# The measure table of a ProbSparse attention kernel built during the score pass; its search results spread by matrix products; one gather for two heads

### What does this kernel compute?

```python
# x: [2, 16384, 1024]; 16 heads of 64; u = 50 sampled keys
Q = (x @ Wq.T + bq)...; K = (x @ Wk.T + bk)...; V = (x @ Wv.T + bv)...
K_samp = K[:, :, idx_k, :]
scores = jnp.einsum('bhld,bhud->bhlu', Q, K_samp) * scale
M = scores.max(-1) - scores.mean(-1)
_, top_idx = jax.lax.top_k(M, u)                       # 50 tokens of each head
Q_top = jnp.take_along_axis(Q, top_idx[..., None], axis=2)
attn = jax.nn.softmax(jnp.einsum('bhud,bhld->bhul', Q_top, K) * scale, axis=-1)
ctx_top = jnp.einsum('bhul,bhld->bhud', attn, V)
ctx = jnp.broadcast_to(V.mean(axis=2, keepdims=True), (Bv, H, Lv, dk))
ctx = ctx.at[bidx, hidx, top_idx].set(ctx_top)
# ctx @ Wo.T + bo, then x = x + layernorm(layernorm(x) -> attention)
# then the layer with four experts (argmax routing, gelu, Wo), x = x + layernorm(...)
```

### Which lines change?

The layout of W is made in the score pass. The measures of eight tiles go to a 128 x 128 tile M8 (16 heads x 8 tiles); TensorE transposes it in one instruction, and ScalarE copies it to 128 columns of W, which is now allocated from the start. Partition h*8+s then holds the tiles whose number is s modulo 8, so the token number of a place is 8c - 7(c mod 128) + 128s, worked out on VectorE. The sixteen transposes, the four copies and the 16 DMAs of the search stage are gone. The winners' places are spread to 128 partitions by a product with a repeated identity, a mask and a sum instead of 8 DMAs, and the token numbers by a masked product instead of a transpose and 8 DMAs. Two heads lie 56 rows apart, so 8 gathers of 112 rows replace 16 of 50; the inverse roots are taken in four groups of two pairs instead of two of four. The search stage converts 6 pieces of w1 instead of 10, and the attention pass 20 instead of 16. The buffers of normalised tiles are 6 instead of 8.

```diff
...
@@ -128,11 +130,11 @@
     wk_n = sbuf(st_w, "wk_n_s", [128, 8, D], BF16)
     bq_sb = sbuf(st_w, "bq_sb_s", [1, D], BF16)
     st_m = contextlib.ExitStack()
-    M_tm = sbuf(st_m, "M_tm_s", [128, H * 128], F32)
+    W = sbuf(st_m, "W_s", [128, 2048], F32)
     w1_sem = [sem("w1_sem0"), sem("w1_sem1")]
-    W1A, W1B = 6, 16
+    W1A, W1B = 6, 12
     def w1_piece(e, i):
...
@@ -143,7 +145,7 @@
-    XB, XL, XT = 12, 8, 4
+    XB, XL, XT = 12, 6, 4
     pha = contextlib.ExitStack()
     wkT = sbuf(pha, "wkT_s", [128, 8, D], BF16)
     wq_n = sbuf(pha, "wq_n_s", [128, 8, D], BF16)
@@ -166,6 +168,7 @@
     st1 = [sbuf(pha, f"st1_{i}_s", [128, 12], F32) for i in range(4)]
     ve4 = sbuf(pha, "ve4_s", [128, 4], F32)
     mtmp = sbuf(pha, "mtmp_s", [128, 2, 8], F32)
+    M8 = [sbuf(pha, f"M8_{i}_s", [128, 128], F32) for i in range(2)]
     ps_T = [psum(pha, f"ps_xT{i}", [128, D], BF16) for i in range(2)]
     ps_sc = [psum(pha, f"ps_sc{i}", [128, 2, 512], F32) for i in range(2)]
     ps_k = [psum(pha, f"ps_k{i}", [128, 512], F32) for i in range(2)]
...
@@ -267,7 +273,7 @@
                     load(t + XB + 2)
             for i in range(XT):
                 e.wait_ge(a_xw[i], 16 * (NTL // XT))
-            e.wait_ge(a_sp_ld, 48)
+            e.wait_ge(a_sp_ld, 64)
         @blk.scalar
         def _(e):
@@ -292,10 +298,17 @@
                          scale=rs0[0:U, 0:1]).then_inc(a_sx, 1)
             for t in range(3):
                 normalise(t)
+            def measure_out(i):
+                e.wait_ge(a_mt, i + 1)
+                e.activation(W[:, i*128:(i+1)*128], ps_k[i % 2][:, 0:128], AF.Copy).then_inc(a_mc, 1)
             for t in range(NTL):
                 copy_out(t)
                 if t + 3 < NTL:
                     normalise(t + 3)
+                if t % 8 == 3 and t > 8:
+                    measure_out(t // 8 - 1)
+            measure_out(15)
         @blk.tensor
         def _(e):
@@ -349,10 +362,20 @@
             transposes(0)
             e.wait_ge(a_gc, 9)
+            def measure(i):
+                if i >= 2:
+                    e.wait_ge(a_mc, i - 1)
+                e.wait_ge(a_m, 8 * i + 8)
+                e.transpose(ps_k[i % 2][:, 0:128], M8[i % 2][:, :], idf32[:, :]).then_inc(a_mt, 1)
+            e.wait_ge(a_sp_ld, 64)
             for t in range(NTL):
                 if t + 1 < NTL:
                     transposes(t + 1)
                 scores(t)
+                if t % 8 == 1 and t > 8:
+                    measure(t // 8 - 1)
+            measure(15)
         @blk.vector
...
@@ -413,12 +436,15 @@
                 bank = ps_sc[t % 2][:, :, 0:408].rearrange("p h (x c) -> p h x c", c=51)
                 ch.add(e.reduce_max(mtmp[:, :, :], bank[:, :, :, 0:50], axis=AX.X))
                 e.wait_ge(vch.sem, ch.n)
-                e.tensor_tensor(M_tm.ap().rearrange("p (a x j) -> p a x j", a=2, x=8)[:, :, :, t],
+                if t % 8 == 0 and t >= 16:
+                    e.wait_ge(a_mt, t // 8 - 1)
+                e.tensor_tensor(M8[t // 8 % 2].ap().rearrange("p (a x s) -> p a x s", a=2, x=8)[:, :, :, t % 8],
                                 mtmp[:, :, :], bank[:, :, :, 50], ALU.subtract).then_inc(a_m, 1)
                 if t + 8 < NTL:
                     stats(t + 8)
     pha.close()
@@ -427,12 +453,15 @@
     xg8 = sbuf(st_q, "xg8_s", [128, 8, D], F32)
     b_zero = sem("b_zero")
     ph2 = contextlib.ExitStack()
-    MT = sbuf(ph2, "MT_s", [128, H * 128], F32)
-    W = sbuf(ph2, "W_s", [128, 2048], F32)
     cv = sbuf(ph2, "cv_s", [128, 56], F32)
     ci_u = sbuf(ph2, "ci_u_s", [128, 56], U32)
     ci_f = sbuf(ph2, "ci_f_s", [128, 56], F32)
-    soff = sbuf(ph2, "soff_s", [128, 1], F32)
+    cp_u = sbuf(ph2, "cp_u_s", [128, 56], U32)
+    cp_f = sbuf(ph2, "cp_f_s", [128, 56], F32)
+    sel = sbuf(ph2, "sel_s", [128, 82], F32)
+    rep16 = sbuf(ph2, "rep16_s", [H, 128], F32)
+    wpr = sbuf(ph2, "wpr_s", [128, 8, 7], F32)
+    Lx = sbuf(ph2, "Lx_s", [128, 16, 7], F32)
     iota448 = sbuf(ph2, "iota448_s", [128, 448], F32)
     cvh = sbuf(ph2, "cvh_s", [H, 448], F32)
     table = sbuf(ph2, "table_s", [128, 448], F32)
...
@@ -458,32 +482,21 @@
     b_win = sem("b_win")
     b_pos = sem("b_pos")
     b_idx = sem("b_idx")
-    b_ixT = sem("b_ixT")
-    b_ixTc = sem("b_ixTc")
-    b_idxT = sem("b_idxT")
+    b_ix = sem("b_ix")
     with nc.Block() as blk:
         @blk.sync
         def _(e):
-            e.dma_start(soff[:, :], soff_d).then_inc(b_cld, 16)
+            e.dma_start(sel[:, :], sel_d).then_inc(b_cld, 16)
+            e.dma_start(rep16[:, :], rep16_d).then_inc(b_cld, 16)
             e.dma_start(iota448[:, :], iota448_d).then_inc(b_cld, 16)
-            for h in range(H):
-                b = h // 4
-                e.wait_ge((b_mtv, b_mta)[b % 2], b // 2 + 1)
-                e.dma_start(W[h*8:(h+1)*8, :].rearrange("s (t p) -> s t p", t=16),
-                            MT[:, h*128:(h+1)*128]).then_inc(b_w, 16)
             e.wait_ge(b_cv, 1)
             e.dma_start(cvh[:, :].rearrange("h (s c) -> h s c", s=8), cv[:, :]).then_inc(b_cvh, 16)
             e.wait_ge(b_ci, 1)
             for r in range(8):
                 e.dma_start(table[r*16:(r+1)*16, :].rearrange("h (s c) -> h s c", s=8),
                             ci_f[:, :]).then_inc(b_tab, 16)
-            e.wait_ge(b_win, 1)
-            for r in range(8):
-                e.dma_start(pos7[r*16:(r+1)*16, :], wp_f[:, r*7:(r+1)*7]).then_inc(b_pos, 16)
-            e.wait_ge(b_ixTc, 1)
-            for r in range(8):
-                e.dma_start(idxT_f[r*7:(r+1)*7, :], idx7T[:, r*16:(r+1)*16]).then_inc(b_idxT, 16)
+            e.wait_ge(b_cld, 48)
         @blk.gpsimd
         def _(e):
@@ -493,27 +506,18 @@
         @blk.tensor
         def _(e):
-            for b in range(4):
-                for j in range(4):
-                    h = 4 * b + j
-                    tr = e.transpose(ps_mt[b][:, j*128:(j+1)*128], M_tm[:, h*128:(h+1)*128], idf32[:, :])
-                tr.then_inc(b_mt, 1)
+            e.wait_ge(b_cld, 48)
+            e.wait_ge(b_win, 1)
+            e.matmul(ps_wp[:, 0:56], rep16[:, :], wp_f[:, :], start=True, stop=True).then_inc(b_pos, 1)
             e.wait_ge(b_idx, 1)
-            e.transpose(ps_ix[0:7, :], idx7[:, :], idf32[:, :]).then_inc(b_ixT, 1)
-        @blk.scalar
-        def _(e):
-            for b in (1, 3):
-                e.wait_ge(b_mt, b + 1)
-                e.activation(MT[:, b*512:(b+1)*512], ps_mt[b][:, :], AF.Copy).then_inc(b_mta, 1)
+            e.matmul(ps_ix[0:112, 0:8], Lx[:, :, :].rearrange("p a j -> p (a j)"), sel[:, 72:80],
+                     start=True, stop=True).then_inc(b_ix, 1)
         @blk.vector
         def _(e):
             ch = vch
-            for b in (0, 2):
-                e.wait_ge(b_mt, b + 1)
-                e.tensor_copy(MT[:, b*512:(b+1)*512], ps_mt[b][:, :]).then_inc(b_mtv, 1)
-            e.wait_ge(b_w, 16 * H)
+            ch.add(e.memset(idxv8.ap(), 2.0e9))
+            e.wait_ge(a_mc, 16)
             for r in range(7):
                 if r:
                     e.wait_ge(vch.sem, ch.n)
@@ -527,8 +531,13 @@
                                            in_values=W[:, :], imm_value=-3.0e38))
             e.wait_ge(vch.sem, ch.n)
             e.engine_nop().then_inc(b_cv, 1)
-            e.wait_ge(b_cld, 32)
-            e.tensor_scalar(ci_f[:, :], ci_u[:, :], soff[:, :], None, ALU.add).then_inc(b_ci, 1)
+            e.wait_ge(b_cld, 48)
+            ch.add(e.tensor_scalar(cp_u[:, :], ci_u[:, :], 127, None, ALU.bitwise_and))
+            ch.add(e.tensor_scalar(ci_f[:, :], ci_u[:, :], 8.0, sel[:, 80:81], ALU.mult, ALU.add))
+            e.wait_ge(vch.sem, ch.n)
+            ch.add(e.tensor_scalar(cp_f[:, :], cp_u[:, :], 7.0, None, ALU.mult))
+            e.wait_ge(vch.sem, ch.n)
+            e.tensor_tensor(ci_f[:, :], ci_f[:, :], cp_f[:, :], ALU.subtract).then_inc(b_ci, 1)
             e.wait_ge(b_cvh, 16)
             for r in range(7):
                 if r:
@@ -542,7 +551,12 @@
                                            in_values=cvh[:, :], imm_value=-3.0e38))
             e.wait_ge(vch.sem, ch.n)
             e.tensor_copy(wp_f[:, :], wp_u[:, :]).then_inc(b_win, 1)
-            e.wait_ge(b_pos, 16 * 8)
+            e.wait_ge(b_pos, 1)
+            ch.add(e.tensor_tensor(wpr[:, :, :], ps_wp[:, 0:56].rearrange("p (r j) -> p r j", j=7),
+                                   sel[:, 0:56].rearrange("p (r j) -> p r j", j=7), ALU.mult))
+            e.wait_ge(vch.sem, ch.n)
+            ch.add(e.reduce_sum(pos7[:, :], wpr[:, :, :].rearrange("p r j -> p j r"), axis=AX.X))
+            e.wait_ge(vch.sem, ch.n)
             e.wait_ge(b_tab, 16 * 8)
             for j in range(7):
                 if j:
@@ -550,11 +564,11 @@
                 ch.add(e.scalar_tensor_tensor(junk448[:, :], iota448[:, :], pos7[:, j:j+1], table[:, :],
                                               ALU.is_equal, ALU.mult, accum_out=idx7[:, j:j+1]))
```

(82 more changed lines are left out.)

### Where does the old version spend its time?

The page is one execution under the profiler, slowest core; times in us unless marked ns, Lnnn a source line. Parts: engine busy times, 40 slices in busy tenths (PEclk is TensorE's granted clock), DMA queues, the critical chain, the costliest instruction groups (busy, mean ns, idle before and its releaser), DMA issues. The chain is left out here.

```text
span 3453.0 us, 48473 instructions; the slowest of 8 cores (3418.1 to 3453.0 us)
## 1 busy us (share of the span) xinstructions
PE 2597.1 (75%) x16802; PEld 1563.6 (45%) x16866; DVE 1632.4 (47%) x2255; ACT 1006.0 (29%) x1342; POOL 1100.9 (32%) x1043
## 2 busy tenths in 40 slices
PE   3999998004898989889551333599989989989986
PEld 2455554003454545555221211465665665665662
DVE  4666664073566666666553653222332332332334
ACT  1455554002444343444311110221221221222220
POOL 1111111002466666676611223222222232222221
PEclk9999999556999999999875565799999999999998
DMA  6977774903454544545369930555455455455440
GB/s 152 242 216 209 227 210 107 111 14 87 132 152 116 150 138 129 144 122 152 87 120 214 249 100 1 172 208 172 143 183 188 141 192 181 141 191 183 142 169 14
DMA packets 148010, 517.98 MB, mean 150 GB/s; under 512 B 22906, under 2 KB 25706, under 8 KB 127292
## 3 DMA queue, kind: packets, MB, share of 16 engines
q0 software_dynamic: 54784, 268.74, 30.2%
q1 hardware_dynamic: 92988, 246.15, 23.1%
HBM read 492.49 MB, written 118.59 MB: 177 GB/s over the span
## 5 line engine op out<-in xcount | busy, mean ns | idle before, releaser
L1796 PE MATMUL ps_w<-tT_s,ring_w 128*128 128x256 bf16 x4864 | 565.1, 280 | 75.4 <-DMA ring_w<-w1b,idxW_s 72.9
L1796 PEld LDWEIGHTS ps_w<-tT_s,ring_w 128*128 128x128 bf16 x4864 | 486.1, 101 | 156.8 <-issue 88.8
L1771 ACT ACTIVATE hT_s<-ps_w,b1j_s 128x256 bf16<-128x256 f32 x608 | 288.3, 474 | 873.8 <-PE ps_w L1796 872.2
L1810 PE MATMUL ps_o<-woS_s,hT_s 128*128 128x512 bf16 x2375 | 525.4, 379 | 3.0
L887 PE MATMUL ps_s<-A_bf_s,xlT_s 128*128 128x400 bf16 x2048 | 396.6, 351 | 84.2 <-ACT S_s L840 78.3
L344 PE MATMUL ps_sc<-G_bf_s,xT_s 128*128 128x408 bf16 x2048 | 397.8, 337 | 5.2 <-ACT xT_s L287 5.1
L775 PE MATMUL ps_x<-P_s,xl_s 128*128 128x401 bf16 x2048 | 376.2, 336 | 14.4 <-DVE acc_s L961 10.0
L1810 PEld LDWEIGHTS ps_o<-woS_s,hT_s 128*128 128x128 bf16 x2432 | 235.6, 98 | 286.5 <-issue 8.5
L887 PEld LDWEIGHTS ps_s<-A_bf_s,xlT_s 128*128 128x128 bf16 x2048 | 206.7, 102 | 256.6 <-issue 132.6
L816 POOL TENSOR_TENSOR acc_s<-acc_s,sB_s 128x802 f32<-128x802 f32 x120 | 261.0, 2175 | 103.1 <-DVE acc_s L961 96.1
L922 DVE TENSOR_TENSOR gmax_s<-gmax_s,S_s 128x800 f32<-128x800 f32 x127 | 162.9, 1283 | 269.6 <-ACT S_s L840 223.7
(11 more groups left out here) (285 smaller groups left out, 2663.5 us busy)
## 6 DMA issues: line engine op xcount, KB each, us to landing
x_in<-x SPq DMA_DIRECT2D x128, 512.0 KB, 6.1
xi_s<-x SPq DMA_DIRECT2D x128, 512.0 KB, 4.6
xlnT<-xT_s SPq DMA_DIRECT2D x128, 256.0 KB, 4.1
w1b<-w1p POOLq DMA_DIRECT2D x32, 1024.0 KB, 12.9
xlT_s<-xlnT SPq DMA_DIRECT2D x128, 256.0 KB, 4.4
y1x<-y1x_s SPq DMA_DIRECT2D x32, 514.0 KB, 9.8
xq_in<-xq SPq DMA_DIRECT2D x32, 512.0 KB, 6.5
woS_s<-wof POOLq DMA_DIRECT2D x4, 2048.0 KB, 74.7
```

The lines of the kernel that those rows point to most:

```text
L1771: e.activation(hT[j % 2][:, f, :], ps_w[n % 3][:, 0:BLK], AF.Gelu, bias=b1j[j % 2][:, f:f+1]).then_inc(m_gl, 1)
L1796: mm = e.matmul(ps_w[n % 3][:, 0:BLK], ring[c % RING][:, k, (f%4)*128:(f%4+1)*128], tT[j % 2][:, k, :], start=(k == 0), stop=(k == 7))
L1810: e.matmul(ps_o[tt][:, hf*512:(hf+1)*512], hT[j % 2][:, f, tt*128:(tt+1)*128], woS[:, f, hf*512:(hf+1)*512], start=(f == 0), stop=False)
```

### How fast was the old version?

| stretch, slowest core | TensorE busy | VectorE busy | GpSimd busy | granted TensorE clock | DMA engines busy |
|---|---|---|---|---|---|
| 100 to 590 us, score pass | 484.95 us | 313.80 us | 52.75 us | 1.00 | 0.72 |
| 594 to 699 us, layout of W | 0.35 us | 0.30 us | 9.80 us | 0.50 | 0.96 |
| 699 to 787 us, search | 0.37 us | 66.19 us | 0.00 us | 0.50 | 0.02 |
| 787 to 850 us, gathers and queries, first tiles of attention | 26.34 us | 26.94 us | 18.39 us | 0.64 | 0.35 |
| 850 to 1440 us, attention pass | 526.25 us | 371.59 us | 364.33 us | 0.97 | 0.49 |

### What happened to the run time?

Run time went down by 3.2%.

The changed kernel takes 0.9679 of the time before (95% interval 0.9644 to 0.9713). Of 3453.63 us that is 111 us less, between 99 and 123, and a time of 3343 us. The ratio compares only executions in which neither half of the chip ran at a lower granted clock than the other; those with such a half took 2 to 8% longer, whichever the kernel. The profiled execution of the changed kernel took 3336.89 us; its slowest core spans 3335.3.

The account below looks back on a forecast made before the run. Between score and attention pass a chain with nothing beside it was taken to bound the kernel. The terms 103 + 11 + 9 - 4 - 5 - 3 sum to 111 us, taken as 112: 3342 us, between 3318 and 3368.

Parts of the forecast that it names:

- Layout: Before the first maximum search: with W ready in the score pass the search starts near 593 instead of 699.44; 103 us off.
- 15 transposes in the score pass: Score pass: 15 transposes in f32 on a TensorE busy for 484.95 of 490 us cost about 4 us.
- Places and token numbers: Search stage: small products, about 1.5 us each, replace DMA waits of 6.37 and 7.11 us; 11 us off.
- Gathers and statistics: End of the chain: eight gathers need about 11 us and VectorE's statistics end earlier by the same; 9 us off.
- The small DMA of the candidates: After the first search: it waits behind six pieces of w1, which run until about 655 us; 5 us lost.
- Four more pieces in the attention pass: Attention pass, DMA engines busy for 0.49: four more pieces of w1 cost perhaps 3 us.
- a rival: Displaced transfers and crawling table DMAs lose 50 us in both: 3392 us, within 2%; chance of within 2% is 0.03.
- The first half: Attention pass: the transfers displaced into it delay its loads, group by group; part of 50 us lost in both.
- The second half: Search stage: the table's eight DMAs crawl behind w1 pieces at 6.4 us each; part of 50 us lost in both.
- The rival's price: Search stage: 6.4 us for each of the table's eight DMAs behind w1 pieces, as those of W did.

### Why was the prediction right, and where its terms were wrong?

The main cause of the 111 us gained is that the first maximum search no longer waits for DMAs that share the DMA engines with the conversion of w1. VectorE had waited 105.14 us for the 16 DMAs that lay out the measure table; with the table built in the score pass it starts at 594.18 us on the slowest core with no wait. The 105 us belong to the pairing of the two, not to the layout DMAs alone: with the search stage's pieces of w1 moved to the attention pass and the layout left as before, the same wait was 19.07 us, and that kernel was 98 us faster (some 7 of them from the new spread of the pieces at the end of the attention pass). With the layout changed and all ten pieces left in the stage, the kernel was 73 us faster. With no pieces in the stage on either side, everything else in the change is worth 39 us.

Term by term, as medians of the eight cores:

- Layout, 103 us off, less 4 us for 15 transposes in the score pass, so 99 us. Measured together: 104.4 us. The transposes are 16, the last of them behind the last tile, at 0.30 to 0.33 us each, 5 us of TensorE time. But the end of the score pass, where the next block's first DMA is issued, moved only from 592.2 to 593.6 us. That is 1.3 us, and the six kernels spread over more than that (590.9 to 594.3). The 4 us were put too high. The prediction told the wait rightly; it did not say what the wait was made of, though the trace before had pieces of w1 going out 10 us apart for as long as the layout took.
- Places and token numbers by products instead of DMAs, 11 us off, with 1.5 us assumed for each product. Measured: 4.6 + 7.0 = 11.6 us, with waits of 0.90 and 0.77 us for the products.
- Gathers and statistics, 9 us off. Measured: 8.7 us. The gathers of 112 rows cost no more to issue than those of 50 (0.92 us).
- The small DMA of the candidates behind the pieces of w1, 5 us lost. This term was mis-sized: it lost 13.6 us, a wait of 14.78 us on the slowest core where it had been 1.80. The place was right and the mechanism too: with no pieces in the stage the two searches lie 51.4 us apart instead of 64.5. The prediction let the pieces run until about 655 us; the first search takes 49 us, so its DMA goes out near 642, and a wait until the pieces end was already 13 us by its own figures, not 5. That is what was measured: the small packets moved one for one with w1's from 651 to 657 us, and 1,248 of them in the 3 us behind that. With ten pieces running on, the same DMA took 32.6 us, so in the changed kernel only the end of the pieces cut it short.
- Four more pieces in the attention pass, 3 us lost. This step had the wrong sign. The pass took 819 to 821 us from its first to its last score product with 16, 20 and 26 pieces alike. What the prediction missed is the end of the pass. Before, the last piece was issued behind the last group at 1715.98 us, and GpSimd waited 11.73 us for it before the next block; the new distribution ends a group earlier, and this wait is 2.42 us. That is a gain of 8.4 us, and putting the old split back lost 7.7 of it.

The prediction's terms sum to 111 us, of which it made 112. The misses are 5 us too much charged for the transposes and their side effects, 9 us too little lost at the candidates and 11 us too little gained in and behind the attention pass. The last two nearly cancel, and the profiled executions, 121 us apart by their medians, differ by more than the ratio over all executions says. That the forecast of 3342 us met the measured 3343 to 1 us is therefore in part luck.

The prediction named a rival: pieces displaced into the attention pass delay its loads, and the small DMAs that spread the candidates' token numbers crawl behind w1. The first half is refuted for the pass itself by the kernel with 26 pieces there. The second half is in the trace, but did not reach the chain: these DMAs landed after 13.0 us instead of 2.0, and the second search with its 15 us lay between their issue and their use. It was close to mattering: with ten pieces in the search stage they landed after 52.3 us, and on the slowest core VectorE waited 7.5 us for them. The rival's price of 6.4 us for each such DMA was an average that hid how the layout's DMAs went: one issue took 82.6 us and most 0.6.

Left open: why the stretch from the end of the attention pass to the first product of the expert layer took 481 us in the two kernels with 26 pieces in the attention pass and 475 to 477 in the others; and why the candidates' packets moved one for one with w1's and the layout's only one for two (155 beside 316 from 610 to 670 us). Not separated by any run are the products, the gathers of 112 rows and the 6 buffers in place of 8. And of the 121 us between the profiled medians, the last 2.2 arise in the expert layer, which the change does not touch; they are no more than its spread between kernels (1236 to 1243 us).

### What carries over to other kernels?

A long wait for small DMAs says first what else is in the queues: look at the bytes and packets of each queue in that stretch, and price the DMAs in a run with the bulk transfer moved away, before their layout is blamed. A bulk transfer that nothing needs soon belongs in a stretch bound by an engine (here the attention pass took ten pieces more, 0.49 to 0.62 of the DMA engines, and was not longer), neither beside a chain of small DMAs nor as the last thing that a block's end waits for. When a chain is shortened, check which transfers it now overlaps: here 13.6 us came back that way.

### What did the runs show of the hardware?

- One DMA of 28 KB landed after 15.7 us beside the end of a bulk transfer and after 32.6 us in the middle of one; with none beside it, after 2.0 us. The size of a small DMA says nothing of its time there.
- Small packets (224 bytes) moved one for one with w1's of 22 KB, 192 beside 192 from 658 to 694 us. When w1's data ended, 1,056 of them moved in 6 us.
- SyncE's issue of a DMA can be held up as well: beside the pieces of w1 one of 16 issues took 82.6 us, and without them the longest took 0.8 us.
- A gather of 112 rows and one of 50 took GpSimd the same 0.92 to 0.93 us to issue.
